# Small tables of the scan made in later steps, fewer zeros set, spare matmuls, last output block summed by VectorE, stores on two queues

## The diff under test

Before the scan: ScalarE instead of VectorE makes the high part of the second half of the last token block, and TensorE gets six spare matmuls. At the scan's start: GpSimd sets to zero only those elements that are read before they are written, and ScalarE no longer waits for it. The copies of the wrapped row move to steps 4 and 6, and the small tables (`wd1` to `wdiff`) to step 8. In the last three steps TensorE gets 3, 3 and 7 spare matmuls of 512 columns. In the output: the last block is transposed, added and stored third (`TURNS`), its weighted sum is made by three VectorE operations and no longer by ScalarE and GpSimd, and two of the nine stores are issued by ScalarE.

```diff
@@ token_phase, scalar
-                for h in range(HALVES if j < N - 2 else 1):
+                for h in range(1 if j == N - 2 else HALVES):
                     act.activation(xr_cols(0, h, j), by_segment(p_wT[j % 2][h]), ACT.Copy, scale=H_SCALE)\
                         .then_inc(xhi_ready, 1)
@@ token_phase, tensor
-            def spare(n):
+            def spare(n, into=p_v):
                 for _ in range(n):
-                    pe.matmul(p_v[:], ones16[:], wsp[:, 0, 0].rearrange("p h e -> p (h e)"), start=True, stop=True)
+                    pe.matmul(into[:], ones16[:], wsp[:, 0, 0].rearrange("p h e -> p (h e)"), start=True, stop=True)
...
             projected(slice(1 + 5 * KSEG, keep["early_segs"]), False)
+
+            pe.wait_ge(xlo_ready, N - 1)
+            spare(6, p_wT[1][0])
@@ token_phase, vector
-                if j < N - 2:
-                    dve.wait_ge(xhi_ready, j * HALVES + h + 1)
-                elif h == 0:
-                    dve.wait_ge(xhi_ready, (N - 2) * HALVES + j - (N - 2) + 1)
+                if j == N - 2 and h == 1:
+                    dve.wait_ge(xhi_dve, 1)
                 else:
-                    dve.wait_ge(xhi_dve, j - (N - 2) + 1)
+                    dve.wait_ge(xhi_ready, j * HALVES + h + 1 - int(j == N - 1))
...
-            for j in (N - 2, N - 1):
-                xhi(j)
-                xlo(j, 1)
-                xlo(j, 0).then_inc(xlo_ready, 1)
+            xhi(N - 2)
+            xlo(N - 2, 1)
+            xlo(N - 2, 0).then_inc(xlo_ready, 1)
+            xlo(N - 1, 0)
+            xlo(N - 1, 1).then_inc(xlo_ready, 1)
@@ scan_phase
+        TURNS = [0, 1, N - 1, *range(2, N - 1)]
+        LATE_STORES = (N - 3, N - 1)
@@ scan_phase, gpsimd
-            for t in (hop, cpair, fo):
-                pool.memset(t[:], 0.0).then_inc(zeroed, 1)
-            pool.wait_ge(small_in, 64)
...
+            pool.memset(fo[:, :, 0, :, 0], 0.0).then_inc(zeroed, 1)
+            pool.memset(cpair[:, :, 0, 1::2], 0.0).then_inc(zeroed, 1)
+
+            def small():
+                pool.wait_ge(small_in, 64)
...
+            def wrapped(part):
                 pool.tensor_copy(xr[:, part, :, L, 0:S], xr[:, part, :, 0, 1:S + 1]).then_inc(wrap_row, 1)
...
                     full_h(pool, h, full_at(h, t), S).then_inc(h_out[h], 1)
-            for n in range(N + 1):
-                if n < N:
+                if t in (4, 6):
+                    wrapped((t - 4) // 2)
+                elif t == 8:
+                    small()
+            for n in range(N):
+                if n < N - 1:
...
@@ scan_phase, sync
+            for m in range(N):
+                if m not in LATE_STORES:
+                    sp.wait_ge(rows_ready, m + 1)
+                    sp.dma_start(out_rows(TURNS[m]), done_rows(TURNS[m])).then_inc(stored, 16)
@@ scan_phase, scalar
-            act.wait_ge(zeroed, 3)
...
+            for m in LATE_STORES:
+                act.wait_ge(rows_ready, m + 1)
+                act.dma_start(out_rows(TURNS[m]), done_rows(TURNS[m])).then_inc(stored, 16)
@@ scan_phase, tensor
+            def spare(n):
+                for _ in range(n):
+                    pe.matmul(gp[1 - (N_GROUPS - 1) % 2][0][0][:], wih[:, 0, 0, 0, :],
+                              wih[:, 0, 1, 0:4, :].rearrange("p m c -> p (m c)"), start=True, stop=True)
...
                         x_matmul(grp, work)
+                else:
+                    spare(3 if t < STEPS - 1 else 7)
...
-            for n in range(N):
-                pe.wait_ge(part_ready, n + 1)
-                if n == 3:
+            for m, n in enumerate(TURNS):
+                if n == N - 1:
+                    pe.wait_ge(last_part, 1)
+                else:
+                    pe.wait_ge(part_ready, n + 1)
+                if m == 3:
                     pe.wait_ge(broken_ready, 1)
-                reach(pe, rows_ready, n - 3)
-                turned(n).then_inc(part_psum, 1)
+                reach(pe, rows_ready, m - 3)
+                turned(n, m).then_inc(part_psum, 1)
@@ scan_phase, vector
-            dve.wait_ge(zeroed, 3)
+            dve.wait_ge(zeroed, 2)
...
+            last = cols(N - 1)
+            dve.wait_ge(twice_ready, N)
+            dve.scalar_tensor_tensor(sums[:, last], w[(N - 1) % AHEAD][:], nfw[:, 0:1], sums[:, last], ALU.mult, ALU.add)\
+                .then_inc(last_step, 1)
+            dve.wait_ge(last_step, 1)
+            dve.scalar_tensor_tensor(sums[:, last], inc[:, last], fmb[:, 0:1], sums[:, last], ALU.mult, ALU.add)\
+                .then_inc(last_step, 1)
             dve.wait_ge(tot_ready, 1)
+            dve.wait_ge(last_step, 2)
+            dve.tensor_scalar(sums[:, last], sums[:, last], totb[:, 0:1], None, ALU.add).then_inc(last_part, 1)
+            for m, n in enumerate(TURNS):
+                dve.wait_ge(part_psum, m + 1)
+                if n == N - 1:
+                    dve.wait_ge(last_part, 1)
+                added(n, m).then_inc(rows_ready, 1)
```

More of the change, by code:

```diff
@@ L1206, in scan_phase @@
         part_ready = sem("part_ready")
+        last_step = sem("last_step")
+        last_part = sem("last_part")
         part_psum = sem("part_psum")
@@ L1225, in _ @@
         def _(pool):
-            for t in (hop, cpair, fo):
-                pool.memset(t[:], 0.0).then_inc(zeroed, 1)
-            pool.wait_ge(small_in, 64)
[L1231 to L1238, removed]
+            pool.memset(fo[:, :, 0, :, 0], 0.0).then_inc(zeroed, 1)
+            pool.memset(cpair[:, :, 0, 1::2], 0.0).then_inc(zeroed, 1)
+            def small():
+                pool.wait_ge(small_in, 64)
+                pool.tensor_tensor(wd1[:], wlin[:, :, 1], wlin[:, :, 0], ALU.subtract).then_inc(small_ready, 1)
+                pool.tensor_tensor(margin[:], blin[:, 0:1], blin[:, 1:2], ALU.subtract).then_inc(small_ready, 1)
+                pool.tensor_scalar(nfw[:], fwt[:], -1.0, None, ALU.mult).then_inc(small_ready, 1)
+                pool.tensor_tensor(fmb[:], fwt[:], bwt[:], ALU.subtract).then_inc(small_ready, 1)
+                pool.wait_ge(small_ready, 4)
+                pool.tensor_copy(wdiff[:], wd1[:].unsqueeze(2).broadcast_to([P, HALVES, P])).then_inc(small_ready, 1)
+            def wrapped(part):
                 pool.tensor_copy(xr[:, part, :, L, 0:S], xr[:, part, :, 0, 1:S + 1]).then_inc(wrap_row, 1)
@@ L1264, in _ @@
                 sp.dma_start(dst[:], src).then_inc(small_in, 16)
-            for n in range(N):
-                sp.wait_ge(rows_ready, n + 1)
-                sp.dma_start(out_rows(n), done_rows(n)).then_inc(stored, 16)
+            for m in range(N):
+                if m not in LATE_STORES:
+                    sp.wait_ge(rows_ready, m + 1)
+                    sp.dma_start(out_rows(TURNS[m]), done_rows(TURNS[m])).then_inc(stored, 16)
             sp.wait_ge(stored, 16 * N)
@@ L1299, in _ @@
             act.wait_ge(small_ready, 5)
-            for n in range(N + 1):
-                if n < N:
-                    act.activation(sums[:, cols(n)], hid[:, 0, cols(n)], ACT.Copy, scale=2.0).then_inc(twice_ready, 1)
+            for n in range(N):
+                act.activation(sums[:, cols(n)], hid[:, 0, cols(n)], ACT.Copy, scale=2.0).then_inc(twice_ready, 1)
+                if n < N - 1:
                     act.wait_ge(w_ready, n + 1)
@@ L1313, in _ @@
             act.wait_ge(tot_ready, 1)
-            for n in range(N):
+            for n in range(N - 1):
                 act.wait_ge(part_sum, n + 1)
@@ L1403, in logits, with turned @@
                 return mm
-            def turned(n):
+            def turned(n, m):
                 for t in range(TILES):
-                    mm = pe.transpose(p_part[n % 4][:, t * P:(t + 1) * P],
+                    mm = pe.transpose(p_part[m % 4][:, t * P:(t + 1) * P],
                                       sums[:, n * OUT + t * P:n * OUT + (t + 1) * P], ident[:])
@@ L1454, in _ @@
                     reach(pe, again_rows, n - 3)
-                    turned(n).then_inc(again_psum, 1)
+                    turned(n, n).then_inc(again_psum, 1)
         @block.vector
         def _(dve):
-            dve.wait_ge(zeroed, 3)
+            dve.wait_ge(zeroed, 2)
             def i_times_g(h, par, n):
@@ L1527, in summed, with added @@
                                               w[n % AHEAD][:], start, ALU.mult, ALU.add)
-            def added(n):
-                return dve.tensor_tensor(done_rows(n), p_part[n % 4][:].rearrange("p (t d) -> p t d", d=P), res_rows(n),
+            def added(n, m):
+                return dve.tensor_tensor(done_rows(n), p_part[m % 4][:].rearrange("p (t d) -> p t d", d=P), res_rows(n),
                                          ALU.add)
@@ L1546, in _ @@
             dve.tensor_scalar(broken[:], p_part[3][0:1, 0:1], P - 0.5, None, ALU.is_lt).then_inc(broken_ready, 1)
-            dve.wait_ge(tot_ready, 1)
-            for n in range(N):
-                dve.wait_ge(part_psum, n + 1)
```

(8 more changed lines are left out.)

## What the kernel has to compute

```python
h = tokenizer(x)                      # silu and sigmoid branches, two products
h = concatenate([h, txt], axis=1)     # (4, 4608, 256)
h = h + attention(layernorm(h))       # linear attention, 4 heads of 32
h = h + ffn(layernorm(h))             # below

def ffn(x):                           # LSTM, H = 256, then running sums
    def step(carry, xp):
        h, c = carry
        gates = xp + h @ W_hh.T
        i, f, g, o = split(gates, 4)
        c = sigmoid(f) * c + sigmoid(i) * tanh(g)
        h = sigmoid(o) * tanh(c)
        return (h, c), h
    lstm_out = scan(step, (0, 0), x @ W_ih.T + b_ih + b_hh)
    g = argmax(lstm_out @ W_lin.T + b_lin)          # 0 or 1, per token
    w = g * lstm_out
    inc = cumsum(w, axis=1)
    return 2.0 * lstm_out + (inc - w) * fw_att + (inc[:, -1:] - inc) * bw_att
```

## Where the time went without the edit

| what | us |
|---|---|
| median of 3 runs (lowest to highest) | 640.76 (639.9 to 642.1) |
| the profiled execution: its own time; span of its slowest core | 643.06; 640.9 |
| spans of the 8 cores | 636.3 to 640.9 |
| TensorE busy in the span (mean granted clock) | 598.7 (0.985) |
| start of the scan phase | 230.1 |
| chain of waits: TensorE takes up the products of steps 3 and 4 at | 245.83 and 248.87 |
| last matmul of the scan, last full h | 602.8, 604.4 |
| ScalarE's last instruction in the first phase ends; VectorE's | 229.10; 229.85 |
| DMA engines' busy share from 631 to 639, in stretches of 1 us | 0.98 to 1.21 |

### Profiler output for the unedited kernel

The page is one execution under the profiler, slowest core; times in us unless marked ns, Lnnn a source line. Parts: engine busy times, 40 slices in busy tenths (PEclk is TensorE's granted clock), DMA queues, the critical chain, the costliest instruction groups (busy, mean ns, idle before and its releaser), DMA issues.

```text
span 640.9 us, 23089 instructions; the slowest of 8 cores (636.3 to 640.9 us)
## 1 busy us (share of the span) xinstructions
PE 598.7 (93%) x9506; PEld 558.7 (87%) x9506; DVE 476.6 (74%) x1531; ACT 377.4 (59%) x1213; POOL 270.7 (42%) x433
## 2 busy tenths in 40 slices
PE   2999999999999869999999999999999999999783
PEld 1788888888878659999999999999999999999533
DVE  4789998888569955777677677776777767777794
ACT  4687888886459944544554455444544445444484
POOL 4579888887835422222222222222222222222194
PEclk9999999999999989999999999999999999999897
DMA  5621011100000000000000000000000000000005
GB/s 156 200 58 35 18 36 34 34 18 2 1 1 2 2 1 2 4 3 3 4 4 3 3 3 3 4 3 3 4 2 3 3 4 4 2 3 3 3 0 150
DMA packets 12395, 13.06 MB, mean 20 GB/s; under 512 B 1656, under 2 KB 11262, under 8 KB 12032
## 3 DMA queue, kind: packets, MB, share of 16 engines
q1 hardware_dynamic: 12288, 11.56, 6.4%
HBM read 9.20 MB, written 2.36 MB: 18 GB/s over the span
## 4 chain that ended last, share of the span: by engine, by line
PE 58%; DVE 2%; issue 1%; POOL 1%; DMA 1%; ACT 0%; SPq 0%; DVEq 0%; POOLq 0%; ACTq 0%
PE bank L1373 29%; PE bank L71 27%; PE bank L1401 1%; PE bank L1407 1%; DVE w L1521 1%; DMA bwt<-bw 1%; DVE inc L1530 0%; POOL sums L1252 0%; POOL sums L1258 0%; DVE cpair L1467 0%; ACT incs L1311 0%; DVE inc L1526 0%; SPq L1264 0%; DVE cpair L1462 0%; POOL hid L1163 0%
## 5 line engine op out<-in xcount | busy, mean ns | idle before, releaser
L1373 PE MATMUL bank<-hop,whh 128*128 128x72 f16 x5712 | 206.9, 198 | 5.7 <-DVE hop L1476 3.0
L1373 PEld LDWEIGHTS bank<-hop,whh 128*128 128x128 f16 x5712 | 201.9, 100 | 6.8 <-DVE hop L1472 3.2
L71 PE MATMUL bank<-xr_words,wih 128*128 128x216 f16 (+3 forms) x2016 | 202.3, 253 | 3.2 <-PEq L101 2.1
L71 PEld LDWEIGHTS bank<-xr_words,wih 128*128 128x128 f16 x2016 | 175.7, 98 | 3.9 <-issue 3.5
L1275 ACT ACTIVATE gi<-bank 128x144 f32<-128x144 f32 x240 | 56.6, 288 | 156.8 <-PE bank L1373 154.1
L1462 DVE SCALAR_TENSOR_TENSOR cpair<-gi 128x72 f32<-128x72 f32 x240 | 49.8, 235 | 92.3 <-ACT gi L1275 92.3
L1163 POOL TENSOR_TENSOR hid<-fo,tc 128x72 f32<-128x72 f32 x128 | 48.4, 398 | 148.8 <-ACT tc L1283 148.8
L1467 DVE TENSOR_TENSOR_SCAN cpair<-fo,cpair 128x144 f32<-128x144 f32 x240 | 97.3, 446 | 0.5 <-ACT fo L1278 0.5
L1163 POOL TENSOR_TENSOR warm_h<-fo,tc 128x72 f32<-128x72 f32 x112 | 41.3, 386 | 129.3 <-ACT tc L1283 129.3
L1283 ACT ACTIVATE tc<-cpair 128x72 f32<-128x72 f32 x240 | 64.4, 268 | 31.1 <-DVE cpair L1467 21.1
L1278 ACT ACTIVATE fo<-bank 128x144 f32<-128x144 f32 x240 | 73.5, 307 | 6.1 <-PE bank L1373 0.4
(11 more groups left out here) (166 smaller groups left out, 747.0 us busy)
## 6 DMA issues: line engine op xcount, KB each, us to landing
xc<-x SPq DMA_DIRECT2D x16, 256.0 KB, 2.8
out<-inc SPq DMA_DIRECT2D x9, 256.0 KB, 3.4
xr_words<-w_ih SPq DMA_DIRECT2D x1, 1024.0 KB
xr_words<-w_hh SPq DMA_DIRECT2D x1, 1024.0 KB, 8.5
wun_both<-w_spline SPq DMA_DIRECT2D x3, 256.0 KB, 6.3
rows<-txt SPq DMA_DIRECT2D x2, 256.0 KB, 7.3
ekT_both<-w_ih SPq DMA_DIRECT2D x1, 512.0 KB
squares<-w_qkv SPq DMA_DIRECT2D x1, 384.0 KB, 7.5
```

Source lines behind the costliest of these rows:

```text
L71: return pe.matmul(gate_view(bank)[:, g, :, segs], wih[:, wp, kc, half * 4 + pair * 2 + g, :], xr[:, xp, kc, l0:l0 + GROUP, k0 + segs.star ...
L1373: last = pe.matmul(gates(s, half, m // 2)[:, m % 2, k, :], whh[:, part[0], kc, half * 4 + m, :], hop[:, par, part[1], kc, :], start=False, ...
```

## Expected

TensorE was taken to bound the scan, at 3.04 us a step with the full clock. The terms summed as 640.8 - 6.4 - 1.0 - 1.0 = 632.4 us, with a range of 630.8 to 634.4 us.

## Timing with the edit

New time over old: 0.9940, so faster.

| | before | after |
|---|---|---|
| median of 5 runs, us (lowest to highest) | 640.92 (639.9 to 642.1) | 637.52 (637.32 to 638.8) |
| ratio to before, 95% interval | | 0.9940 (0.9929 to 0.9950) |
| profiled execution: its own time; span of its slowest core | 643.06; 640.9 | 637.45; 635.1 |
| spans of the 8 cores | 636.3 to 640.9 | 631.2 to 635.1 |

What follows compares the result with a forecast made beforehand.

Steps and rivals of the forecast that it cites:

- Scan's start: Start of the scan: no long wait in step 1 and no clock fall, step 4 at about 242.5; 6.4 us gained.
- First logits: Scan's end: spare matmuls hold the clock, so the first w starts at about 606.8, not 607.85; 1.0 us gained.
- Output stage: From the last running sum to the first added output block: about 2.3 us in all; 1.0 us gained.
- The stores: Kernel's end: stores fill the DMA engines from 631 to 639, the end follows the first, a second queue brings little.
- The six spare matmuls before the scan: Stage before the scan: these matmuls, like the high part moved to ScalarE, were to gain nothing.
- The strongest way to the other side: In the scan: denser TensorE gets a lower clock for a part; 2.5% gives back about 9 us, ending at 642.

## Looking back

### Why the prediction was wrong: one term of the output stage had the wrong sign

The forecast was 632.4 us, with 630.8 to 634.4 as its range; 637.52 us were measured, against 640.92 before. The direction was right, the size was not. The main cause of the miss, and the main reason why the kernel gained 3.4 us (3.8 by the ratio) and not 8.4, is a wait of VectorE for GpSimd: the first of the new VectorE operations that sum the last output block read both inputs from SBUF (the on-chip memory) while GpSimd was adding other blocks there back to back, and took 4.65 us instead of 0.75.

- **Scan's start, forecast -6.4 us.** The forecast was that GpSimd, no longer behind the loads and tables, would take `warm_h` at once, so that step 1 has no long wait and the clock doesn't fall behind it. That happened. The stretch from the scan phase's first instruction to the first logit matmul fell from a median of 374.0 us over the eight cores to 368.3, by 5.7 us; against the core that the forecast was read from (374.4) it fell by 6.1. At step 4 the gain was 6.6 us (12.0 us behind the phase's first instruction on the slowest core, 18.6 before), so some 0.5 us were lost in the steps behind it, and why is not shown. With the tables and copies alone moved, the stretch took 368.6 us on four cores and 369.3 on four, and the kernel before became 5.3 us faster (ratio 0.9917), so nearly all of it comes from that part.
- **First logits, forecast -1.0 us.** The spare matmuls were to hold the clock until the logits. The first `w` starts 2.13 us behind the first logit matmul on all cores, where it was 3.3 to 3.8 us on six of the eight: -1.2 to -1.6 us there. How many cores lose it varies: in three further traces of kernels without these spare matmuls it was two of eight each, in the four kernels with them none of 32. So the spare matmuls hold the clock, and what they are worth in one execution depends on whether the slowest core would have lost it.
- **Output stage, forecast -1.0 us.** This is the step that failed: "three VectorE operations (0.75, 0.75 and about 0.4 us) and two tiny ones stand between, about 2.3 us in all". The 0.75 us is the duration of the operation for `w` in the kernel before, which reads one input from PSUM, where the matmul results lie; the forecast had no wait in this term. From the total to the first added block the kernel before took 3.3 us; after the change it is 6.15 us on four cores, the four that end last, and 4.2 us on the other four. So 1.0 us of gain became 2.85 us of loss, 3.9 us more than forecast. With the operands held in PSUM, so that no operation has two SBUF inputs, they took 0.73, 0.75 and 0.75 us, the stage 2.5 us, and the kernel came to a ratio of 0.9877 (0.9859 to 0.9894). The forecast's ratio was 632.4 / 640.8 = 0.9869, within that interval. With GpSimd's additions left out and the operands in SBUF, the first operation took 0.73 us, although ScalarE was working on the same tensor. So it is GpSimd, and not ScalarE, that VectorE waits for. Nor does it take one tensor for both: in the first phase a VectorE subtraction with two SBUF inputs took 1.52 us beside GpSimd work on other tensors, and 0.69 us without.
- **The forecast's sum with the measured terms**: -5.7 - 1.2 + 2.85 = -4.05 us; 3.4 us were measured by the medians, 3.8 by the ratio. Against the forecast the output stage lacks 3.9 us and the scan's start 0.7; the first logits gave 0.2 more.
- **The stores.** The forecast was that the end follows the first store and the second queue brings little. From the first added block to the core's end it is 11.8 to 12.5 us before and 11.8 to 12.9 after, and the DMA engines' busy share is 0.98 or more for eight microseconds in both. In other variants that stretch came to 14.1 and 14.4 us on single cores, so it is not fixed. No run changed the number of queues alone. The Trainium skill, page "Trainium Kernel Development and Optimization", section Key Constraints, says that queues of several engines run on the same 16 DMA engines and save only issue time; the busy share, as high with one queue as with two, agrees with that.
- **The six spare matmuls before the scan, forecast: nothing.** This missed too. Without any spare matmuls the clock fell at the scan's start on four of eight cores, for 1.4 to 1.5 us; with them it fell there on none of 32 cores in four traces. In the time this could not be told from noise (0.9924 against 0.9913). The move of the high part to ScalarE shortened TensorE's idle time before the scan from 2.15 to 2.00 us, close to the nothing that was forecast.
- **The strongest way to the other side**, a lower clock in the dense part of the scan, did not come: the granted clock is 1.00 in each 40 us stretch from 250 to 570.

What VectorE did in the kernel before could have raised the question. Each of its long operations beside GpSimd's additions took one input from a PSUM bank (`w<-bank,margin,hid`, `inc<-bank,inc,w`), even the constant ones of the running sum. The page "SBUF — State Buffer" of the Trainium skill, section Who interferes with whom, says that a VectorE instruction with two SBUF inputs contends with a GpSimd instruction that reads SBUF, and that the issue order decides which one blocks. On the contention the traces agree: the operation took 4.65 us where GpSimd went on, and 0.95 where VectorE came next and GpSimd's 1.27 us addition took 1.73. On the order they don't bear it out: the recorded starts are alike in both cases, as VectorE's operation begins 0.40 to 0.43 us before the GpSimd addition under way ends, on all 16 cores of the two traces that have it beside GpSimd's additions.

The last block's part alone, added to the kernel before, made it slower by 0.25% (ratio 1.0025, 1.0010 to 1.0039); the rest of the change without it came to 0.9913 (0.9895 to 0.9932). The two ratios multiplied give 0.9938, against the measured 0.9940 (0.9929 to 0.9950), so the measured outcome is the two parts together.

### What to carry to other kernels

A duration from a row holds for the memories that its operands lie in: before giving VectorE work beside a busy GpSimd, count the SBUF inputs of each operation, and hold one of them in PSUM where there is room. A busy partner that runs back to back can hold an operation up for its whole queue and not for one instruction: here for three more additions. When an early engine waits for a queue of small work, look at what the wait does to the clock as well: here the wait, the low clock behind it and the shorter zeroing made up 5.7 us, and moving a few tiny operations gave nearly all of it.

### What the runs showed of the hardware

- By the recorded starts (GpSimd's are rough), the order between VectorE and GpSimd is not first come, first served. On the slowest core VectorE's operation was there at 617.34, while a GpSimd addition ran; when that ended, at 617.75, the next GpSimd addition went first, and the two after it as well, until 621.43. On four other cores VectorE's operation arrived just as late in a GpSimd addition, and got in right behind it. In the two traces with this operation beside GpSimd's additions, the 16 cores show only these two outcomes: 4.65 to 4.67 us on ten, 0.95 to 0.98 us on six. What decides between them is open.
- A VectorE `tensor_scalar` on 512 float32 columns took 0.49 us from SBUF to SBUF and 0.75 us from PSUM, but 1.31 us from SBUF where GpSimd's additions ran.
- The granted clock differed between cores that did the same work: with the tables alone moved, TensorE was idle for 2.1 to 2.2 us before the scan on all eight, and the clock fell from 1.00 to 0.50 on four cores and stayed at 1.00 on four. With the six spare matmuls this idle time was 0.7 us, and the clock stayed at 1.00 on all 32 cores of four traces. Which core it hits is not settled by these runs.
- The time from the first added output block to the core's end differs between executions: 11.8 to 12.9 us in the kernels before and after, 11.9 to 14.1 us with the operands in PSUM, 11.9 to 14.4 us with the last block as before and no spare matmuls. On such cores a part of the gain was given back in the stores. Why was not tried.
